# A selective scan with its step size made by one Softplus function in place of five operations, and with a third decay buffer and a third row buffer

## The diff under test

ACT makes delta from `pre` in one pass of its Softplus function for each block. The four blocks of a chunk stand at slots 22, 23, 26 and 27, with a load of the softplus table before the first and of the exp table after the last. In these six slots no decay is made; slots 16 to 21 make two each. The passes of DVE and the additions of POOL for delta are gone. Of the buffers that they used (`soft`, half of `work`), the memory goes to a third buffer of `avals` and a third of `bT`, so that a decay may be made 12 scans ahead; the statistics stage has seven landing buffers in place of six. Some early weights lie in other buffers, and the second preparations of the first chunk come at earlier groups.

```diff
+NA = 3
+NB = 3
-LANDINGS = 6
+LANDINGS = 7
-PE_AT = {..., "dbl": 8, "pre0": 17, "pre1": 21, "pre2": 25, "pre3": 29,
+PE_AT = {..., "dbl": 8, "pre0": 17, "pre1": 18, "pre2": 22, "pre3": 23,
-          "abs0": 18, "exp0": 19, "log0": 20, "whole0": 22, "abs1": 22, "exp1": 23, "log1": 24,
-          "whole1": 26, "abs2": 26, "exp2": 27, "log2": 28, "whole2": 30, "abs3": 30, "exp3": 31, "log3": 32,
-          "whole3": 34, "BT": 40, ...}
+          "soft0": 22, "soft1": 23, "soft2": 26, "soft3": 27,
+          "BT": 40, ...}
+TWO_DECAYS = range(16, 22)
+NO_DECAY = range(22, 28)
-          "sum0": 21, "lost0": 23, "sum1": 25, "lost1": 27, "sum2": 29, "lost2": 31, "sum3": 33, "lost3": 35,
-POOL_AT = {7: ("add_delta", 0), 9: ("add_delta", 1),
-           11: ("round_up", 0), 12: ("round_up", 1), 13: ("round_back", 0), 14: ("round_back", 1)}
+POOL_AT = {7: ("round_up", 0), 9: ("round_up", 1), 11: ("round_back", 0), 13: ("round_back", 1)}
+def decays_at(slot):
+    if slot in TWO_DECAYS:
+        first = TWO_DECAYS.start + 2 * (slot - TWO_DECAYS.start)
+        return [first, first + 1]
+    return [] if slot in NO_DECAY else [slot]
...
-            def add_delta(Q, q, half):
...
-                g.tensor_tensor(delta[:, q, cs], soft[:, cs], lost[:, cs], ALU.subtract).then_inc(delta_ready, 1)
...
-                    a.activation(expo[:, i], bank[:, :], ACT.Abs).then_inc(abs_ready, 1)
-                    a.activation(expo[:, i], expo[:, i], ACT.Exp, scale=-1.0).then_inc(e_ready, 1)
-                    a.activation(delta[:, q, i], expo[:, i], ACT.Ln, bias=1.0).then_inc(logs_ready, 1)
-                    a.activation(bank[:, :], expo[:, i], ACT.Identity, bias=1.0).then_inc(whole_ready, 1)
+                elif what == "soft":
+                    if i == 0 and kind != "pro":
+                        a.preload_act_table_set("softplus")
                     bank = take(kind, K, f"pre{i}")
+                    a.activation(delta[:, q, i], bank[:, :], ACT.Softplus).then_inc(delta_ready, 1)
+                    if i == NC - 1 and kind != "pro":
+                        a.preload_act_table_set("natural_log_exp_and_others")
...
-                    wait(act, b_ready, (s - 1) * NC)
+                    wait(act, b_ready, (s - NB + 1) * NC)
...
-                        wait(act, scan_done, unit - 2 * NC + 1)
-                        if unit >= 2 * NC:
-                            decay(K, q, n, c)
+                        for local in decays_at(n * NC + c):
+                            ahead = K * (NS * NC) + local
+                            wait(act, scan_done, ahead - NA * NC + 1)
+                            if ahead >= 2 * NC:
+                                decay(K, q, *divmod(local, NC))
...
-                v.scalar_tensor_tensor(soft[:, i], bank[:, :], 0.0, delta[:, q, i],
-                                       ALU.max, ALU.add).then_inc(sums_ready, 1)
...
-                v.scalar_tensor_tensor(lost[:, i], bank[:, :], -1.0, expo[:, i],
-                                       ALU.add, ALU.subtract).then_inc(lost_ready, 1)
...
-            taken = {..., "pre": (lost_ready, NC),
+            taken = {..., "pre": (delta_ready, NC),
```

More of the change, by code:

```diff
@@ L45 @@
 STORE_AT = 4
-PE_AT = {"xnT0": 0, "xnT1": 2, "xnT2": 4, "xnT3": 6, "dbl": 8, "pre0": 17, "pre1": 21, "pre2": 25, "pre3": 29,
+PE_AT = {"xnT0": 0, "xnT1": 2, "xnT2": 4, "xnT3": 6, "dbl": 8, "pre0": 17, "pre1": 18, "pre2": 22, "pre3": 23,
          "BT": 37, "turn0": 46, "turn1": 49, "turn2": 52, "turn3": 55}
@@ L54 @@
 ACT_AT = {"xnT0": 2, "xnT1": 4, "xnT2": 6, "xnT3": 8, "dbl": 16,
[3 rows of a table removed]
+          "soft0": 22, "soft1": 23, "soft2": 26, "soft3": 27,
+          "BT": 40, "norm0": 50, "norm1": 53, "norm2": 56, "norm3": 59}
+TWO_DECAYS = range(16, 22)
+NO_DECAY = range(22, 28)
 DVE_AT = {"power0": 3, "power1": 5, "power2": 7, "power3": 8, "step": 14,
-          "sum0": 21, "lost0": 23, "sum1": 25, "lost1": 27, "sum2": 29, "lost2": 31, "sum3": 33, "lost3": 35,
           "turn0": 48, "turn1": 51, "turn2": 54, "turn3": 57}
 TAKE_AT = [9, 10, 11, 12]
-POOL_AT = {7: ("add_delta", 0), 9: ("add_delta", 1),
-           11: ("round_up", 0), 12: ("round_up", 1), 13: ("round_back", 0), 14: ("round_back", 1)}
+POOL_AT = {7: ("round_up", 0), 9: ("round_up", 1), 11: ("round_back", 0), 13: ("round_back", 1)}
 POOL_FIRST = {0: ("round_up", 0), 1: ("round_up", 1), 2: ("round_back", 0), 3: ("round_back", 1)}
@@ L70 @@
             17: ["xnT0", "xnT1"], 19: ["xnT2", "xnT3"], 21: ["dbl"], 23: ["BT", "pre0"], 25: ["pre1"],
-            29: ["pre2"], 31: ["pre3"], 38: ["turn0", "turn1"], 40: ["turn2", "turn3"]}
+            26: ["pre2"], 27: ["pre3"], 31: ["turn0", "turn1"], 33: ["turn2", "turn3"]}
 ACT_EARLY = {2: ["magnitude"], 5: ["WxT", "WdtT"], 11: ["wT0", "wT1"], 12: ["std"], 13: ["wT2", "wT3"],
              15: ["norm0", "norm1"], 16: ["norm2", "norm3"], 18: ["xnT0", "xnT1"], 20: ["xnT2", "xnT3"],
[3 rows of a table removed]
+             22: ["dbl"], 24: ["BT", "soft0"], 25: ["soft1"], 27: ["soft2"], 28: ["soft3"]}
 DVE_EARLY = {4: ["wmax"], 7: ["wmax_row"], 9: ["w_scale"], 10: ["part_A"], 13: ["rstd"], 14: ["w_power"],
-             15: ["w_step"], 16: ["diagonal"], 26: ["sum0"], 28: ["lost0", "sum1"], 30: ["lost1"],
-             32: ["sum2"], 34: ["lost2", "sum3"], 36: ["lost3"], 39: ["turn0", "turn1"], 41: ["turn2", "turn3"],
+             15: ["w_step"], 16: ["diagonal"], 32: ["turn0", "turn1"], 34: ["turn2", "turn3"],
              62: ["part_B"]}
+def decays_at(slot):
[3 more added lines that the diff above has]
+    return [] if slot in NO_DECAY else [slot]
 PROLOGUE = [name for names in PE_EARLY.values() for name in names] + ["amaxT", "amaxB"]
@@ L164, in build @@
         delta = sb("delta", [P, 2, NC, L])
-        soft = sb("soft", [P, NC, L])
         xn = sb("xn", [P, NC, D])
@@ L168, in build @@
         BT = sb("BT", [P, 2, NC, NS])
-        work = sb("work", [P, 2, NC, L])
-        expo = work[:, 0]
-        shift = lost = work[:, 1]
+        shift = sb("shift", [P, NC, L])
         xq = sb("xq", [P, 2, NC, L], BF16)
         dbl = sb("dbl", [P, L])
-        bT = sb("bT", [P, 2, NC, D])
-        avals = sb("avals", [P, 2, NC, L])
+        bT = sb("bT", [P, NB, NC, D])
+        avals = sb("avals", [P, NA, NC, L])
         h = sb("h", [P, NH, NC, L])
@@ L199, in build @@
         scales = sb("scales", [P, 8])
-        ring = [avals[:, 0], avals[:, 1], h[:, 0], h[:, 1], h[:, 2], duT[:, 1]]
+        ring = [avals[:, 0], avals[:, 1], h[:, 0], h[:, 1], h[:, 2], duT[:, 1], avals[:, 2]]
         groups = tiles // GROUP
@@ L235, in by_group @@
             return t.rearrange("p (g t) -> p g t", t=GROUP)
-        w_in = work[:, 0]
+        w_in = delta[:, 0]
         ones = xt[:, 2, 2, 0:P]
@@ L241, in build @@
         bias2 = xt[0:2, 2, 3]
[L242 to L245, removed]
+        bias_hi = xt[0:2, 2, 2]
+        Wx_in = xnT[0:RANK + 2 * NS, 0, 0, :]
+        Wdt_in = xnT[:, 0, 1, 0:NC * RANK].rearrange("p (c r) -> p c r", c=NC)
+        wTf = shift[:, :, :]
         def squares(b):
@@ L296, in build @@
         BT_ready = sem("BT_ready")
[L297 to L302, removed]
         delta_ready = sem("delta_ready")
@@ L439, in _ @@
             halves_of = [slice(0, NC // 2), slice(NC // 2, NC)]
-            def add_delta(Q, q, half):
-                cs = halves_of[half]
-                pool.wait_ge(sums_ready, NC * Q + 2 * half + 2)
-                pool.wait_ge(lost_ready, NC * Q + 2 * half + 2)
-                g.tensor_tensor(delta[:, q, cs], soft[:, cs], lost[:, cs], ALU.subtract).then_inc(delta_ready, 1)
             def round_up(Q, q, half):
@@ L458, in round_back @@
                 g.tensor_tensor(xq[:, q, cs], shift[:, cs], xq[:, q, cs], ALU.subtract).then_inc(xq_ready, 1)
-            stages = {stage.__name__: stage for stage in (add_delta, round_up, round_back)}
-            for half in range(2):
-                add_delta(0, 0, half)
+            stages = {stage.__name__: stage for stage in (round_up, round_back)}
             def body(kind, K, q):
@@ L512, in event @@
                 what, i = parts(name)
-                if what == "abs":
-                    wait(act, bias_ready, min(Q, 1))
                 if what == "xnT":
@@ L527, in event @@
                                  ACT.Copy).then_inc(BT_ready, 1)
-                elif what == "abs":
-                    if kind == "pro":
-                        wait(act, weights_turned, 6)
+                elif what == "soft":
+                    if i == 0 and kind != "pro":
+                        a.preload_act_table_set("softplus")
                     bank = take(kind, K, f"pre{i}")
-                    a.activation(expo[:, i], bank[:, :], ACT.Abs).then_inc(abs_ready, 1)
-                elif what == "exp":
-                    act.wait_ge(abs_ready, Q * NC + i + 1)
-                    a.activation(expo[:, i], expo[:, i], ACT.Exp, scale=-1.0).then_inc(e_ready, 1)
-                elif what == "log":
```

(35 more changed lines are left out.)

## The computation

```python
xn = layernorm(x)                                   # x: 32 x 1024 x 512
x_dbl = xn @ W_x.T                                  # 64 + 16 + 16 columns
delta_r, B, C = split(x_dbl, [64, 80])
delta = softplus(delta_r @ W_dt.T + b_dt)           # 1024 x 512 per batch
a = exp(delta[..., None] * -exp(log_A))             # 16 states
b = delta[..., None] * B[:, :, None, :] * xn[..., None]
h[l] = a[l] * h[l-1] + b[l]                         # scan along the 1024 steps
y = einsum('bldn,bln->bld', h, C) + xn * D_param
ffn = fake_quant_fp8(xn) @ fake_quant_fp8(weight).T + bias
out = x + y + ffn                                   # fp8 scales from maxima over all batches
```

## Where the time went without the edit

| | |
|---|---|
| median of 3 runs | 1052.92 us |
| the profiled execution | 1056.32 us |
| its span on the slowest core (all cores 1041.9 to 1054.5) | 1054.5 us |
| busy over the span: ACT, DVE | 944.4 us (90%), 944.3 us (90%) |
| busy over the span: PE, POOL | 857.6 us (81%), 738.3 us (70%) |
| busy in 100 to 200 us: DVE, ACT, POOL; DMA share | 96.3, 94.6, 4.7 us; 0.92 |
| granted TensorE clock, 300 to 1000 us | 0.98 to 1.00 |

### Profiler output for the unedited kernel

How to read it: one execution, slowest core, us unless ns; L and a number is a source line. 1 busy time by engine, 2 the same in 40 slices (tenths; PEclk the granted TensorE clock), 3 DMA queues, 4 the chain that set the end, 5 groups by cost and what they waited for, 6 DMA issues and landing times.

```text
span 1054.5 us, 17608 instructions; the slowest of 8 cores (1041.9 to 1054.5 us)
## 1 busy us (share of the span) xinstructions
PE 857.6 (81%) x6236; PEld 715.7 (68%) x6236; DVE 944.3 (90%) x957; ACT 944.4 (90%) x1801; POOL 738.3 (70%) x444
## 2 busy tenths in 40 slices
PE   3789888882588878988898888888878988897897
PEld 3678778781476757776676667676757776676775
DVE  3999999998888998899899889988998899898987
ACT  1988999899499999999999799999989999998984
POOL 0003000000699997999899879989997999899996
PEclk8977989896699999999999999999999999999999
DMA  8987989991013114212311321122113112111311
GB/s 250 336 259 255 293 276 307 337 298 30 21 40 82 41 40 102 71 41 68 105 41 41 91 82 41 49 83 81 41 50 109 54 42 88 45 41 40 100 52 60
DMA packets 40685, 118.16 MB, mean 112 GB/s; under 512 B 5043, under 2 KB 5043, under 8 KB 33430
## 3 DMA queue, kind: packets, MB, share of 16 engines
q1 hardware_dynamic: 40598, 117.04, 35.6%
HBM read 108.37 MB, written 8.65 MB: 111 GB/s over the span
## 4 chain that ended last, share of the span: by engine, by line
PE 26%; ACT 22%; POOL 18%; DVE 17%; issue 11%; DMA 3%; SPq 2%; DVEq 0%; POOLq 0%; ACTq 0%
POOL h L476 13%; PE BP L1125 10%; ACT bT L554 7%; ACT avals L560 6%; PE Y L1085 6%; DVE bT L865 5%; DVE h L919 5%; PE M L998 2%; ACT h L585 2%; PE Y L1103 2%; DMA duT<-in_L_attn_u 2%; DVE soft L782 2%; DVE xt L817 2%; POOL work L452 2%; POOL xq L458 2%
## 5 line engine op out<-in xcount | busy, mean ns | idle before, releaser
L476 POOL TENSOR_TENSOR h<-h,crep 128x1024 f32<-128x1024 f32 x256 | 604.3, 2373 | 36.5 <-DVE h L919 26.0
L1125 PE MATMUL BP<-ident,bT 128*128 128x128 f32 x2048 | 327.6, 284 | 101.0 <-DVE h L919 49.0
L554 ACT ACTIVATE bT<-duT,BT 128x512 f32<-128x512 f32 x512 | 362.9, 710 | 43.8 <-PE BP L1125 42.9
L1125 PEld LDWEIGHTS BP<-ident,bT 128*128 128x128 f32 x2048 | 230.6, 142 | 199.0 <-DVE h L919 103.2
L560 ACT ACTIVATE avals<-delta,Aneg 128x512 f32<-128x512 f32 x512 | 362.3, 709 | 0.1
L919 DVE TENSOR_TENSOR_SCAN h<-avals,state,BP 128x512 f32<-128x512 f32 x256 | 314.1, 1267 | 31.5 <-PE BP L1125 12.7
L919 DVE TENSOR_TENSOR_SCAN h<-avals,BP 128x512 f32<-128x512 f32 x256 | 302.6, 1210 | 40.2 <-ACT avals L560 23.0
L1085 PE MATMUL Y<-ident,h 128*128 128x128 f32 x2048 | 307.6, 274 | 6.4 <-POOL h L476 6.4
L1085 PEld LDWEIGHTS Y<-ident,h 128*128 128x128 f32 x2048 | 240.7, 141 | 7.8 <-POOL h L476 7.8
L474 POOL COPY state<-h 128x2 f32<-128x2 f32 x128 | 26.3, 206 | 123.2 <-DVE h L919 123.0
L446 POOL TENSOR_TENSOR delta<-soft,work 128x1024 f32<-128x1024 f32 x16 | 37.8, 2364 | 69.2 <-DVE work L791 69.2
(11 more groups left out here) (166 smaller groups left out, 1019.6 us busy)
## 6 DMA issues: line engine op xcount, KB each, us to landing
crep<-c_rows SPq DMA_DIRECT2D x128, 256.0 KB, 3.3
h<-in_L_attn_u SPq DMA_DIRECT2D x30, 1024.0 KB, 7.6
avals<-in_L_attn_u SPq DMA_DIRECT2D x22, 1024.0 KB, 8.7
duT<-in_L_attn_u SPq DMA_DIRECT2D x10, 1024.0 KB, 8.3
xt<-in_L_attn_u SPq DMA_DIRECT2D x8, 1024.0 KB, 7.1
out<-xt SPq DMA_DIRECT2D x8, 1024.0 KB, 6.0
work<-in_L_ffn_weight SPq DMA_DIRECT2D x1, 1024.0 KB
c_rows<-dbl SPq DMA_DIRECT2D x8, 32.0 KB, 6.9
```

What stands on the lines that cost most here:

```text
L476: g.tensor_tensor(hn, hn, crep[:, step % NCREP].unsqueeze(1).to_broadcast([P, NC // 2, L]), ALU.mult).then_inc(prod_done, 1)
L554: ins = a.activation(bT[:, s % 2, i], duT[:, q, i], ACT.Copy, scale=BT[:, q, i, n:n + 1])
L1125: last = t.transpose(BP[unit % NBP][:, j * P:(j + 1) * P], bT[:, buffer, j, c * P:(c + 1) * P], ident[:, :])
```

## A guess before measuring

The prediction took ACT, POOL and DVE to bound the loop together. 31 us from the loop and 2 us from the statistics made 33 us, 1053 to 1020 us, with 8 in 10 between 1004 and 1038.

## Timing with the edit

The edit saved 3.5% of the run time.

The changed kernel takes 1015.13 us (median of 4 runs, 1014.09 to 1018.06) against 1050.84 us for the one before (1047.46 to 1060.18). The ratio is 0.9651, 95% interval [0.9584, 0.9718]: 3.5% faster.

The account below looks back on a forecast made before the run.

Parts of the forecast that it names:

- two terms of the sum: The parts of the forecast gain: 31 us from the loop's seven chunks and 2 us from the statistics.
- Three engines bound the loop together, and a gain needs work to leave all three.: In the loop, ACT, POOL and DVE, each busy about 88 to 93 of 97 us, set the pace together.
- the Softplus stretch: ACT's six slots without decays in each chunk: passes and table loads cost about 8.3 us, roughly the slots' 9 us.
- ScalarE becomes the tightest engine.: In the loop after the change, ACT loses net 3.7 us a chunk and is the tightest engine, near 88 us.
- The loop: 31 us forecast: The chunk falls from 97 to about 92.5 us: 4.5 us in each of 7 chunks, 31 us.
- ScalarE's lead: Third row buffer allows ACT another step ahead; third decay buffer lets it enter the Softplus stretch twelve decays ahead.
- scans hardly starve: During ACT's six slots without decays in each chunk, scans should hardly run out of decays.
- The feared way to the other side: PE waits at slot 22 for the first Softplus; some 6 us stop in each of seven chunks, about 1055 us.
- The statistics: 2 us forecast: The first delta, made during the statistics, frees 5 us of DVE and as much of ACT; 2 us counts.
- the input stream, at a DMA share near 0.9, would keep most of the gain: During the statistics the input stream also runs near its limit, so only 2 us of the freed 5 counts.

## Afterwards

### Why the prediction was right, and which of its steps were not

The forecast was 1020 us (1004 to 1038), faster by over 1% with a chance of 0.86. It is 1015.13 us against 1050.84, ratio 0.9651. Side, size and range hold; two terms of the sum missed in opposite directions, and one statement about the limit was wrong.

**The main cause.** One Softplus pass in place of four ScalarE passes, two VectorE operations and half a GpSimd addition empties the slots in which that work stood. Of the 35.7 us, 24 stand with the buffers and landings as they were (1026.4 us); the other 11 come with the third row buffer (10 us in chunks 0 to 7) and the seventh landing.

A chunk is 64 slots, one scan each. Slots 24 to 36 fell from 20.8 to 15.5 us, slots 12 to 20 rose by 2.3 us, and the rest of the chunk kept its time. In us, from scan start to scan start, means of chunks 1 to 6 and medians of the eight cores:

| kernel | 0 to 12 | 12 to 20 | 20 to 24 | 24 to 36 | 36 to 44 | 44 to 60 | 60 to 64 |
|---|---|---|---|---|---|---|---|
| before | 19.6 | 10.9 | 7.0 | 20.8 | 12.0 | 21.2 | 5.0 |
| after | 19.7 | 13.2 | 7.0 | 15.5 | 12.1 | 21.1 | 5.0 |
| buffers and landings as before | 19.7 | 12.9 | 8.1 | 15.5 | 12.1 | 21.2 | 5.0 |
| VectorE's work back, slots 47 to 57 | 19.5 | 12.9 | 7.1 | 15.5 | 12.1 | 25.4 | 4.7 |
| GpSimd's work back | 20.8 | 12.3 | 8.0 | 15.5 | 12.1 | 21.1 | 5.8 |
| all three back, VectorE's at slots 21 to 35 | 20.5 | 12.5 | 10.1 | 18.7 | 12.9 | 21.1 | 6.3 |

Slots 24 to 36 of chunk 2 on one core, before and after; the columns are time, then busy us of TensorE, its weight loads, VectorE, ScalarE and GpSimd:

```profile
499.62:520.31 20.69, 16.47 (x121) 13.29 (x121) 17.76 (x19) 20.60 (x36) 16.65 (x12) 1.00 0.35 93
```

```profile
489.80:505.34 15.54, 15.09 (x121) 12.93 (x120) 13.78 (x13) 15.51 (x25) 13.93 (x12) 1.00 0.43 120
```

VectorE's waits in the same two stretches (total us, times, longest us):

```profile
DVE h L919 <- ACT avals L560: 2.9, 6, 0.7
```

```profile
DVE h L878 <- PE BP L1081: 3.0, 4, 1.4
```

Before, ScalarE was busy 20.60 of 20.69 us here, VectorE stood idle 2.9 us, and all of that idle time ended with a decay. So the trace names ScalarE as the engine that set the pace of these slots. VectorE comes close behind: in the kernel with all the work back, in which its eight operations stood at slots 21 to 35, these slots took 18.7 us and VectorE was never idle (17.85 of 17.85 us in chunk 2; some of its operations were longer than the old ones). Both had to lose work to come to 15.5 us.

After, VectorE's waits there (3.0 us) end with TensorE's transposes, and TensorE is busy 15.09 of 15.54 us, though two of its four products for `pre` left these slots. ScalarE is still never idle, but it works ahead: with six more of its passes at slots 28 to 38 these slots take the same 15.5 us. The gain here doesn't need the buffers, as the third row of the table shows. No run put ScalarE's old passes back alone at their old place, so how the 5.3 us divide between the engines rests on the trace and not on a run.

Over the run: chunks 1 to 6 gain 2.8 us each, chunk 7 gains 3.2 us, chunk 0 5.9 us. Chunk 7 prepares nothing; its slots 4 to 12 fell from 15.9 to 12.8 us. With GpSimd's two additions put back, slots 4 to 8 of it take 7.3 us, against 5.5 in the changed kernel and 7.7 in the one before, so most of that part belongs to GpSimd.

**What work put back costs.** With eight VectorE operations of 0.67 us put back in each chunk and everything else kept, the kernel takes 1039.6 us, and chunks 1 to 7 665.3 us against 644.8. With GpSimd's two additions alone put back (2.15 us each, the old ones 2.36) it takes 1031.4 us, and these chunks 658.3. With the work of all three engines back (1040.5 us) they take 665.1 us. The costs do not add. That 665.3 and 665.1 are near the old kernel's 665.0 is luck: VectorE's eight operations stood at slots 47 to 57, and the loss lies in slots 44 to 60, while the old kernel lost its time in slots 24 to 36. With the work of ScalarE and GpSimd back and VectorE alone relieved, these chunks take 658.9 us with the third buffers and 668.7 without.

**"Three engines bound the loop together, and a gain needs work to leave all three."** Half right. It was read from busy times over a whole chunk, and no stretch is like that average: ScalarE had no room in slots 24 to 36, VectorE was close to it there, and GpSimd's work shows in the first slots of a chunk. Put back behind the Softplus stretch, beside GpSimd's additions, ScalarE's six passes a chunk added 0.6 us in seven chunks; that says that ScalarE has room at those slots now, and not that it had room at the old ones.

**"ScalarE becomes the tightest engine."** By busy time yes (566.6 us of 600, the highest), but it doesn't set the pace. Six more passes a chunk, 26 us of work, cost 7.6 us, and two of the six stood just ahead of the Softplus stretch. After the change the scans wait for TensorE's transposes, 49.3 us in 600 us, and for decays only 9.2; ScalarE itself stands still for VectorE's products, 20.2 us.

**The loop: 31 us forecast, 26 measured** (5.9 in chunk 0, 20.2 after it). The term was 4.5 us a chunk, from 4.7 us of work that leaves GpSimd, 5.3 that leaves VectorE and 3.7 that leaves ScalarE. Chunks 1 to 6 gain 2.8 us. Two things that the sum left out work against each other. In slots 24 to 36 ScalarE loses more than its net 3.7 us (it is busy 20.6 us before and 15.5 after), as its Softplus passes and the decays of six slots come earlier, and these slots gain 5.3 us. Slots 12 to 20 give 2.3 us back, which the forecast put at nothing:

- Slots 16 to 20. The second `pre` product moved from slot 21 to slot 18, so TensorE has four `pre` matmuls of 0.64 us there in place of two. On the core shown TensorE stands idle 0.1 us in these slots in both kernels, and they take 7.0 us in place of 5.3.
- Slots 12 to 16. One bf16 operation of VectorE (128x2048, from the rounding to fp8) takes 2.3 to 3.0 us where it was 0.67 to 1.4 on the same core. In five of chunks 1 to 6 it now begins 0.4 to 0.6 us after a GpSimd product has begun, and in all six it ends 0.55 us after one ends. On the core that was slowest before the change it had taken 2.8 us in every second chunk already. Records (start, duration) before and after, and the product beside the second:

```profile
582.14 0.67 DVE L812 TENSOR_SCALAR xq<-xq 128x2048 bf16<-128x2048 bf16 x1
```

```profile
473.23 2.29 DVE L775 TENSOR_SCALAR xq<-xq 128x2048 bf16<-128x2048 bf16 x1
```

```profile
472.61 2.37 POOL L464 TENSOR_TENSOR h<-h,crep 128x1024 f32<-128x1024 f32 x1
```

So the term of 31 us came out within 5 us of the measured 26 partly by luck.

**The buffers.** The forecast gave ScalarE's lead no number of its own. With two row buffers the kernel takes 1025.9 us, and chunks 0 to 7 10.2 us more. With two decay buffers as well (and six landings) it takes 1026.4 us, and chunks 1 to 7 the same 650.6 us: beside two row buffers the third decay buffer gave nothing that can be seen. The row buffer serves the Softplus stretch. Without it slots 20 to 24 take 8.1 us a chunk in place of 7.0; with the work of ScalarE and GpSimd put back they take 10.2 us without the third buffers and 8.3 with them.

**The Softplus stretch.** Its length is right. It was estimated at 8.3 us; the trace has 7.7 us from the start of the first table load to the next decay (the bT records of both slots 24 and 25 are in the line of three). That scans hardly starve holds for slots 20 to 24, which take 7.0 us as before, but in all of slots 12 to 24 VectorE stands idle 4.0 us a chunk where it was 1.6 (one core). ScalarE's records of the changed kernel (start, duration):

```profile
483.54 1.28 ACT L516 ACT_TABLE_LOAD   x1
484.83 0.60 ACT L518 ACTIVATE delta<-M 128x512 f32<-128x512 f32 x1
485.32 0.71 ACT L532 ACTIVATE bT<-duT,BT 128x512 f32<-128x512 f32 x1
485.94 0.59 ACT L518 ACTIVATE delta<-M 128x512 f32<-128x512 f32 x1
486.42 1.94 ACT L532 ACTIVATE bT<-duT,BT 128x512 f32<-128x512 f32 x3
488.25 0.59 ACT L518 ACTIVATE delta<-M 128x512 f32<-128x512 f32 x1
488.73 0.72 ACT L532 ACTIVATE bT<-duT,BT 128x512 f32<-128x512 f32 x1
489.35 0.59 ACT L518 ACTIVATE delta<-M 128x512 f32<-128x512 f32 x1
489.96 1.28 ACT L520 ACT_TABLE_LOAD   x1
491.25 0.72 ACT L538 ACTIVATE avals<-delta,Aneg 128x512 f32<-128x512 f32 x1
```

The feared way to the other side, TensorE waiting for the first Softplus to free its bank, took 0.8 us in 600 us. It is real where ScalarE has less lead: 10.5 us with two row and two decay buffers.

**The statistics: 2 us forecast, 9.3 measured.** The step that failed was that the input stream, at a DMA share near 0.9, would keep most of the gain. The same core from 100 to 200 us, before and after:

```profile
100.00:200.00 100.00, 91.83 (x624) 82.47 (x622) 97.87 (x103) 96.26 (x278) 4.77 (x2) 0.81 0.95 307
```

```profile
100.00:200.00 100.00, 85.74 (x680) 74.71 (x681) 100.00 (x103) 97.13 (x288) 0.00 (x0) 1.00 0.98 330
```

VectorE goes from 97.9 us to 100.0 of 100, the stream from 307 to 330 GB/s. VectorE, which lost eight operations of 0.67 us here, has no idle time left, and the stream moves more than before: the forecast's limit was not one yet. With the buffers and the six landings of before, the first scan comes at 252.8 us: 6.9 us of the 9.3 without the seventh landing. Another kernel with six landings had it at 255.1 us, those with seven at 250.3 to 252.4 us, so the landing is worth up to some 3 us; its exact part is not settled. Nor is it settled what the rest comes from beyond VectorE's 5.3 us: ScalarE lost passes here too, GpSimd two additions of 2.36 us, and later preparations moved to earlier groups.

**What stays open.** VectorE's repeats that last as long as the old operations stand at slots 47 to 57, and the old ones stood at 21 to 35, so what VectorE's work cost at its old place was not measured cleanly. Nor was ScalarE's, as its repeats are six passes, most of them at other slots than the old sixteen. What moving the `pre` products is worth was not run by itself either.

### What to carry to other kernels

Where three engines are above 88% busy in a loop, cut the loop into stretches before saying which of them bounds it. Here the totals pointed at VectorE alone: with its work put back, chunks 1 to 7 took 665.3 us, and 665.0 in the old kernel. The slots say otherwise. The added time lay where the work had been put, while the old kernel had lost its time in slots where ScalarE was busy 20.60 of 20.69 us. So put work back at the place it came from; at another place the run shows only what that place can bear. The costs of work put back do not add: 20.5 us for VectorE's, 13.5 for GpSimd's, 20.3 for all three engines'. An operation that a change replaces can't be stood in for by any operation of the same length: which memories it reads, and what else uses them then, counted for more than its 0.67 us.

### What the runs showed of the hardware that was not expected

- A VectorE operation with both operands in SBUF took up to 2593 ns (median 666) beside GpSimd's products; the same operation with one operand in PSUM stayed within 656 to 668 ns in all 56 cases. Put into each chunk eight at a time, and with ScalarE's passes nearer to the Softplus stretch, the first kind came with a time 32 us longer (1073.0 against 1040.5 us); the parts of the two differences were not separated.
- A table load costs little more than its own record. In the records above, the load starts at 483.54 us and the Softplus pass at 484.83, 1.29 us later; the next load and its decay are also 1.29 us apart. The Trainium skill ("ScalarE: Activation LUTs", section "What ACT_TABLE_LOAD costs") has 1283 ns for the load, which the trace agrees with, and 1380 ns of drain beside it, 2.66 us for a switch. By that, two switches a chunk would be 5.3 us, an estimate from that page. Here the last pass before the load, an overlap of about 0.1 us lost, ends where the load begins, and no drain of that size stands in the trace: the two switches take 2.6 us.
- Softplus costs ScalarE hardly more than the absolute value: on 128x512 from PSUM it took 594 ns, the absolute value 587 ns before.
- A VectorE operation with a single tensor of input, in SBUF, was held up beside a GpSimd product too: the bf16 one of 128x2048 took 0.67 us at its shortest and 2.29 us where it began 0.62 us after a product of 2.37 us (records above).
